# Toeplitz rows on ScalarE's DMA queue, the first tile's gates ahead of late weights, and an earlier norm chain for the second tile

## The chip, the cores and the metric

The kernel runs on the 8 cores of one Trainium2 chip. Each core computes one sequence of the batch with the same program, and no data go between cores. The metric is the device time of one execution in microseconds (us), which is that of the slowest core. On each core five instruction queues run side by side and meet in semaphores only: TensorE (PE) for matmuls, VectorE (DVE), ScalarE (ACT), GpSimd (POOL), and SyncE (SP), which here issues all DMAs.

## The reference

One decoder layer on x of 256 tokens by 256 features and a context of the same size, each in float32:

```python
x = layernorm(x + ssm(x))                 # layer norm, input projection, decay convolution, gate, output projection
x = layernorm(x + xattn(x, ctx, ctx))     # 8 heads of 32, mLSTM style
x = layernorm(x + moe(x))                 # 6 experts, top 2, and one shared expert
# ssm: x_mean[t] = sum over u<=t of A_mean[t-u] * B_proj[u], A_mean[j] = mean over d of exp(j * log_A[d])
# xattn: ig, fg = gate_in @ w + b; F = cumsum(log_sigmoid(fg)); log_D = F[s] - F[t] + ig[t] for t <= s
#   D = exp(log_D - max); C = (q k / sqrt(32)) * D; h = C / max(|sum C|, exp(-max)) @ v, then a norm per head
# moe: top 2 of sigmoid(x @ gate_w + gate_b), y = sum_e ge[e] * (silu(x w1) * (x w3)) @ w2, plus the shared one
```

## The kernel before

The 256 tokens are two tiles of 128 (T = 2), the 256 features two chunks (KC = 2). No loop over data is left to a scheduler: each engine's program is a hand-written list of calls, and a step runs when it is the next on its engine and its semaphores have come. So the order of the calls is the order of the work.

**Start.** SP (lines 282 to 317) issues loads in this order: col, x, win, sw, the zero pad of arev, wc, row, raw[0]. It then waits for the decay means (s_dmean), stores them to the scratch tensor arev in DRAM, waits for that store and the pad, and loads two sets of Toeplitz rows from arev (toep, 256 KB each). Behind these come wout, cx_t, raw[1], ctb, four pieces of kbd (after POOL has cleared it), and, after a wait for both toep, raw[2] to raw[6]. raw[e] holds the three weight matrices of expert e (0 is the shared one), 768 KB; there are four slots, so raw[4] to raw[6] wait until POOL has done with the expert four before. The convolution with the decays is 16 small matmuls (line 1086), eight for each toep half. It also needs the windows xwin, which ScalarE (L476) and VectorE (L696) copy. Behind it come the select and spread steps (L703 to L708), the mix (L1104), the gate ybuf (L713), the output projection (L1111) and the statistics of layer norm 1 (L718).

**Weights in two parts.** Matmuls in float32r take each weight as a high part wh, rounded by ScalarE (`expert_hi`, L467, 128x512), and a low part wl = raw - wh, by POOL (`expert_lo`, L385, two 128x256 operations for one part). `expert_hi(e, parts)` and `expert_lo(e, parts)` do parts 0 and 1 (the two up matrices) and 2 (down). The list LOWS has the order in which POOL does them, and tells what a waiter counts.

**Power.** The reciprocal roots of the norms are powers on POOL: `rsqrt(n, t)` (L354) for layer norm n and tile t, `head_scale(t)` (L393) for the head norm, `router_exp(t)` (L398) for the router's sigmoid. In POOL's list (L400 on) stand `expert_lo(0)`, `expert_lo(1, (0,))`, `rsqrt(1, 0)`, `rsqrt(1, 1)`, then the products norm_diag and the router's parts, and vc.

**Gates and scores.** x1, the result of layer norm 1, is turned on TensorE (`turn_x1`, L1130), copied by ScalarE to q_t (`copy_q`, L488), and multiplied for the gates (`gates`, L1137). `forget_exp` (L492), `forget_ln`, and on VectorE `log_forget`, `cumulate`, `gate` and `running_max` make the running gate and maximum of a tile; `gate_hi`, `gate_lo`, `max_hi`, `max_lo` split both. The scores come in six units (`scores(u)`, L1146), UNITS = (tile, key tile, parity): units 0 and 1 for tile 0, 2 to 5 for tile 1. `log_decays(u)` (L1157 to L1162) builds the exponent matrix, ScalarE's `decay(u)` takes its exponential, VectorE's `weigh(u)` (L777) multiplies it with the scores, `numerators(u)` (L1176, L1179) sums with vc.

**Head norm and norm 2.** `turn_sums`, `turn_numerators`, `sum_squares` on TensorE, `largest_norm` to `variance` and `scale_heads` (L827), `residual2`, `spread2`, `mean_variance`, `add_eps` on VectorE, `rsqrt(2, t)` on POOL, `normalise(2, t)` (L626), then `turn2(t)`, `x2_hi` (ScalarE) and `x2_lo` (VectorE), and the router's `logits(t)`.

**Experts.** ITEMS has the 14 pairs (expert, tile) in order; tile 1's first is item 5. Item i goes through `up(i)` (L1246 to L1250, TensorE, six matmuls of 512 columns), `silu(i)` (ScalarE), `hidden(i)` (VectorE; L890 with the router's share), `turn_hidden(i)` (L1258), `hidden_hi(i)` (L553, ScalarE, hh), `hidden_lo(i)` (L896, VectorE, hl) and `down(i)` (L1271 to L1273). hh and hl have two buffers before. From item 7 on TensorE's list is a loop of up(i), down(i - 3), turn_hidden(i - 1). The last layer norm and two stores end the program.

Of the kernel before, what the change touches and what calls it, by code (L numbers as in the profile page):

```python
# [72 lines left out]
def build(nc, x, ctx, ctx_t, cols, rows, smallw, win_t, wc_t, wout_t, moe_w, out):  # L73
# [109 lines left out]
    hh = sb("hh", [P, 2, KC, P], F32R)  # L183
    hl = sb("hl", [P, 2, KC, P], F32R)
# [30 lines left out]
    def turned(banks, t):  # L215

        return ps[:, banks[t], 0:S].rearrange("p (c n) -> p c n", c=KC)
# [60 lines left out]
    with nc.Block() as block:  # L278

        @block.sync  # L280
        def _(sp):
# [5 lines left out]
            sp.dma_start(arev[S:].rearrange("(i j) s -> i (j s)", i=NS), zpad[:]).then_inc(s_pad, 16)  # L287
            sp.dma_start(wc[:], wc_t).then_inc(s_wc, 16)
            sp.dma_start(row[:], rows.partition_broadcast(P)).then_inc(s_row, 16)
            sp.dma_start(raw[:, 0], moe_w[0]).then_inc(s_raw[0], 16)  # L290

            sp.wait_ge(s_dmean, 1)
            sp.dma_start(arev[0:S].rearrange("(i j) s -> i j s", j=PW), decay_rows[:]).then_inc(s_arev, 16)
            sp.wait_ge(s_arev, 16)
            sp.wait_ge(s_pad, 16)
            for i in range(2):
                sp.dma_start(toep[:, i], bass.AP(arev.tensor, (1 - i) * P * NS, [[NS, P], [NS, BR], [1, NS]]))\
                    .then_inc(s_toep[i], 16)
            sp.dma_start(wout[:], wout_t).then_inc(s_wout, 16)
            sp.dma_start(cx_t[:], ctx_t.rearrange("(c p) n -> p c n", p=P)).then_inc(s_cxt, 16)  # L300
            sp.dma_start(raw[:, 1], moe_w[1]).then_inc(s_raw[1], 16)
            sp.dma_start(ctb[:], ctx.rearrange("(t p) d -> p t d", p=P)).then_inc(s_ctb, 16)
# [5 lines left out]
            for i in range(2):  # L308
                sp.wait_ge(s_toep[i], 16)
# [11 lines left out]
        def _(pool):  # L321
# [78 lines left out]
            expert_lo(0)  # L400
            expert_lo(1, (0,))
            rsqrt(1, 0)
            rsqrt(1, 1)
# [7 lines left out]
            gp.tensor_tensor(wr2[:, :, 1, :], wr, wr2[:, :, 0, :].bitcast(F32), ALU.subtract).then_inc(s_wr, 1)  # L411
            pool.wait_ge(s_vm, 1)
# [10 lines left out]
            expert_lo(4, (0,))  # L423
            head_scale(1)
            expert_lo(4, (1,))
            expert_lo(2, (2,))
            rsqrt(2, 1)
            expert_lo(3, (2,))
            expert_lo(4, (2,))
            router_exp(1)  # L430
            for e in range(5, NE + 1):
                expert_lo(e)
# [4 lines left out]
        def _(act):  # L437
# [6 lines left out]
            for c in range(KC):  # L444
                for k in range(2):
# [12 lines left out]
                          scale=col[:, C_LNG + 1:C_LNG + 2]).then_inc(s_xta, 1)  # L458
            sc.preload_act_table(ACT.Silu)
# [9 lines left out]

# [79 lines left out]
            def hidden_hi(i):  # L549
                act.wait_ge(s_ht, i + 1)  # L550
                if i >= 2:
                    act.wait_ge(s_dn, i - 1)
# [845 lines left out]
```

## Time and profile before

| what | value |
|---|---|
| median of 3 runs | 96.34 us (96.25 to 96.71) |
| profiled execution | 96.44 us |
| its slowest core, 3, first to last instruction | 94.7 us |
| spans of cores 0 to 7 | 93.1, 92.0, 92.0, 94.7, 93.8, 92.3, 91.7, 91.4 us |
| TensorE busy | 78.4 us (83%) |
| VectorE, ScalarE, POOL busy | 53.4, 42.3, 46.9 us |
| mean granted TensorE clock, cores 0 to 7 | 0.950, 0.959, 0.954, 0.943, 0.944, 0.956, 0.959, 0.981 |

A profile is one execution, seen on one core; times on it start at that core's first instruction. A busy share is an average over stages that have different limits, so the stages are read one by one. "<-" behind a row names what ended the idle time of its engine. The granted clock is the share of full speed (2.4 GHz) that the chip gave TensorE; 0.50 is its other level, 1.2 GHz.

### The profile page before, as it was taken

The numbers are of one execution on the slowest core, as the hardware profiler recorded it, in microseconds if no ns is written. First come the engines' busy times: TensorE is split into PE (matmuls) and PEld (weight loads), VectorE is DVE, ScalarE is ACT, GpSimd is POOL, SyncE is SP. The second block draws the span as 40 slices with busy tenths as digits, with TensorE's granted clock in tenths as the row PEclk, the third lists the DMA queues.
The fourth block names the chain that finished last, engine by engine and source line by source line (L and its number), as shares of the span: only waits on it lengthen the run. The fifth ranks groups of instructions, "written<-read, shape, count | busy, mean of one in ns | idle before, by whom it ended". The sixth has DMA issues, their size and how long they took to land.

```text
span 94.7 us, 1599 instructions; the slowest of 8 cores (91.4 to 94.7 us)
## 1 busy us (share of the span) xinstructions
PE 78.4 (83%) x523; PEld 62.7 (66%) x523; DVE 53.4 (56%) x164; ACT 42.3 (45%) x98; POOL 46.9 (49%) x93
## 2 busy tenths in 40 slices
PE   4997992998054999599999999976999999999820
PEld 1362780785043999389877788755868888887710
DVE  3698556453070850877773786495497533333570
ACT  5392759801514641443798141244169333333100
POOL 5326494380874089500291759755879970000040
PEclk9999999999955558999999999999999999999998
DMA  0799619799995100800000000082000000000003
GB/s 9 140 262 324 254 19 250 202 301 267 281 384 240 70 0 8 324 0 0 3 7 0 0 0 7 0 226 106 0 0 0 0 0 10 0 0 0 0 0 111
DMA packets 3656, 9.01 MB, mean 95 GB/s; under 512 B 560, under 2 KB 1984, under 8 KB 3648
## 3 DMA queue, kind: packets, MB, share of 16 engines
q1 hardware_dynamic: 3648, 8.91, 30.4%
q8 instruction: 4, 0.07, 0.3%
q14 instruction: 4, 0.03, 0.1%
HBM read 8.63 MB, written 0.28 MB: 94 GB/s over the span
## 4 chain that ended last, share of the span: by engine, by line
PE 53%; DMA 18%; DVE 12%; SPq 5%; issue 4%; ACT 4%; POOLq 1%; POOL 1%; DVEq 0%; ACTq 0%
DMA raw<-in_moe_w 12%; PE ps L1146 8%; PE ps L1246 7%; PE ps L1250 6%; PE ps L1247 6%; DMA arev<-decay_rows 4%; PE ps L1258 3%; SPq L306 3%; PE ps L1271 2%; PE ps L1176 2%; DMA col<-in_cols 2%; PE ps L1273 2%; PE ps L1272 2%; PE ps L1162 2%; PE ps L1157 2%
## 5 line engine op out<-in xcount | busy, mean ns | idle before, releaser
L385 POOL TENSOR_TENSOR wl<-raw,wh 128x256 fp32r<-128x256 f32 x42 | 29.6, 738 | 12.1 <-ACT wh L467 7.7
L354 POOL TENSOR_TENSOR rstd<-rstd,minus_half 128x1 f32<-128x1 f32 x8 | 4.4, 554 | 25.5 <-DVE rstd L622 25.4
L467 ACT ACTIVATE wh<-raw 128x512 fp32r<-128x512 f32 x21 | 12.3, 624 | 8.2 <-DMA raw<-in_moe_w 8.2
L1246 PE MATMUL ps<-wh,xh 128*128 128x512 f32 x28 | 12.1, 434 | 0.0
L1247 PE MATMUL ps<-wl,xh 128*128 128x512 f32 x28 | 11.0, 394 | 0.0
L547 ACT ACTIVATE sil<-ps 128x256 f32<-128x256 f32 x14 | 5.4, 384 | 11.0 <-PE ps L1250 11.0
L890 DVE SCALAR_TENSOR_TENSOR hbuf<-sil,ge,ps 128x256 f32<-128x256 f32 x12 | 5.8, 480 | 6.5 <-ACT sil L547 6.4
L553 ACT ACTIVATE hh<-ps 128x256 fp32r<-128x256 f32 x14 | 5.4, 385 | 8.9 <-PE ps L1258 8.0
L896 DVE TENSOR_TENSOR hl<-ps,hh 128x256 fp32r<-128x256 f32 x14 | 5.9, 422 | 5.4 <-ACT hh L553 5.3
L1250 PE MATMUL ps<-wh,xl 128*128 128x512 f32 x28 | 8.8, 396 | 0.0
L1271 PE MATMUL ps<-wh,hh 128*128 128x256 f32 x28 | 8.2, 294 | 0.3 <-DVE hl L896 0.3
L1146 PE MATMUL ps<-q_t,kbd 128*128 128x128 f32 x48 | 8.2, 342 | 0.0
L1146 PEld LDWEIGHTS ps<-q_t,kbd 128*128 128x128 f32 x48 | 7.9, 258 | 0.2 <-DVE g L749 0.2
L1272 PE MATMUL ps<-wh,hl 128*128 128x256 f32 x28 | 7.9, 281 | 0.0
L1273 PE MATMUL ps<-wl,hh 128*128 128x256 f32 x28 | 7.9, 280 | 0.0
L1006 PE MATMUL ps<-still 128*128 128x512 bf16 x15 | 5.6, 530 | 1.3 <-DVE still L629 1.3
L1258 PE MATMUL ps<-ident,hbuf 128*128 128x128 f32 x28 | 5.6, 280 | 1.0 <-DVE hbuf L890 0.7
L1246 PEld LDWEIGHTS ps<-wh,xh 128*128 128x128 f32 x28 | 5.3, 188 | 1.4 <-issue 0.7
L515 ACT ACTIVATE dec<-ps 128x512 f32<-128x512 f32 x6 | 3.6, 597 | 5.6 <-PE ps L1162 5.4
L1250 PEld LDWEIGHTS ps<-wh,xl 128*128 128x128 f32 x28 | 5.3, 188 | 1.2
L1271 PEld LDWEIGHTS ps<-wh,hh 128*128 128x128 f32 x28 | 5.3, 189 | 1.1 <-issue 0.7
L777 DVE SCALAR_TENSOR_TENSOR cmat<-ps,dec 128x512 f32<-128x512 f32 x6 | 3.9, 679 | 3.6 <-ACT dec L515 3.6
(191 smaller groups left out, 164.9 us busy)
## 6 DMA issues: line engine op xcount, KB each, us to landing
raw<-in_moe_w SPq DMA_DIRECT2D x7, 768.0 KB, 8.5
win<-in_win_t SPq DMA_DIRECT2D x1, 512.0 KB, 6.2
toep<-arev SPq DMA_DIRECT2D x2, 256.0 KB, 3.1
sw<-in_smallw SPq DMA_DIRECT2D x1, 334.0 KB, 6.6
row<-in_rows SPq DMA_DIRECT2D x1, 259.0 KB, 7.2
x_tm<-in_x SPq DMA_DIRECT2D x1, 256.0 KB, 4.2
wout<-in_wout_t SPq DMA_DIRECT2D x1, 256.0 KB, 4.6
cx_t<-in_ctx_t SPq DMA_DIRECT2D x1, 256.0 KB, 6.0
```

Of the source, the lines that this page charges most:

```text
L385: ins = gp.tensor_tensor(wl[e][:, m, c], raw[:, e % RAW_SLOTS, m, c], wh[e][:, m, c].bitcast(F32), ALU.subtract)
L467: sc.activation(wh[e][:, m], raw[:, e % RAW_SLOTS, m], ACT.Copy).then_inc(s_wh, 1)
L890: ins = v.scalar_tensor_tensor(hbuf[:, i % 2, :], sil[:, i % 2, :], ge[:, t, e - 1:e], b, ALU.mult, ALU.mult)
L896: v.tensor_tensor(hl[:, i % 2], turned(HIDDEN, i % 2), hh[:, i % 2].bitcast(F32), ALU.subtract).then_inc(s_hl, 1)
L1146: last_ = te.matmul(ps[:, SCORES[u], i * P:(i + 1) * P], kbd[:, hg, hi_, k * P:(k + 1) * P], q_t[:, hg, t * P:(t + 1) * P], start=True, st ...
L1246: te.matmul(o, xh[:, c, tile], wh[e][:, 0:2, c, :], start=c == 0, stop=False)
L1247: te.matmul(o, xh[:, c, tile], wl[e][:, 0:2, c, :], start=False, stop=False)
L1250: last_ = te.matmul(o, xl[:, c, tile], wh[e][:, 0:2, c, :], start=False, stop=c == KC - 1)
L1258: last_ = te.transpose(turned(HIDDEN, i % 2)[:, f, :], hbuf[:, i % 2, f * P:(f + 1) * P], ident[:])
L1271: te.matmul(o, hh[:, i % 2, f], wh[e][:, 2, f, :], start=False, stop=False)
L1272: te.matmul(o, hl[:, i % 2, f], wh[e][:, 2, f, :], start=False, stop=False)
L1273: last_ = te.matmul(o, hh[:, i % 2, f], wl[e][:, 2, f, :], start=False, stop=e == NE and f == KC - 1)
```

## The change

SP no longer waits for the decay means. raw[0] is issued ahead of wc and row; wout, cx_t, ctb and raw[1] follow at once, then the four pieces of kbd, then raw[2] and the rest. ScalarE issues the store of the decay means behind its xt copy, and the two loads of Toeplitz rows behind xp_t, after a wait for the store and the pad, ahead of its first expert part. POOL does norm_diag and the router's parts first, then `expert_lo(0)`, `rsqrt(1, 0)`, `expert_lo(1, (0,))`, `rsqrt(1, 1)`. The mean of the values (vsum, vmean) moves on VectorE ahead of layer norm 1. On ScalarE, tile 0's forget steps and splits stand ahead of tile 1's and of expert 2, and expert parts move back; on TensorE, scores(0) follows gates(0), and scores(5) follows the log decays. `weigh(1)` stands ahead of tile 1's scan. In the expert stage `scale_heads(1)` and the norm chain of tile 1 move ahead of `hidden_lo(1)`, hidden(3) and down(2); hh and hl get a third buffer; POOL waits for tile 1's norm before parts 2 of experts 3 and 4, and for tile 1's rank before expert 5; and TensorE's loop does two downs at item 9 and one item closer from there.

```diff
     hbuf = sb("hbuf", [P, 2, D])
-    hh = sb("hh", [P, 2, KC, P], F32R)
-    hl = sb("hl", [P, 2, KC, P], F32R)
+    hh = sb("hh", [P, 3, KC, P], F32R)
+    hl = sb("hl", [P, 3, KC, P], F32R)
     nlg, pe_, ge = (sb(n, [P, T, NE]) for n in ("nlg", "pe_", "ge"))
...
             sp.dma_start(arev[S:].rearrange("(i j) s -> i (j s)", i=NS), zpad[:]).then_inc(s_pad, 16)
+            sp.dma_start(raw[:, 0], moe_w[0]).then_inc(s_raw[0], 16)
             sp.dma_start(wc[:], wc_t).then_inc(s_wc, 16)
             sp.dma_start(row[:], rows.partition_broadcast(P)).then_inc(s_row, 16)
-            sp.dma_start(raw[:, 0], moe_w[0]).then_inc(s_raw[0], 16)
-
-            sp.wait_ge(s_dmean, 1)
-            sp.dma_start(arev[0:S].rearrange("(i j) s -> i j s", j=PW), decay_rows[:]).then_inc(s_arev, 16)
-            sp.wait_ge(s_arev, 16)
-            sp.wait_ge(s_pad, 16)
-            for i in range(2):
-                sp.dma_start(toep[:, i], bass.AP(arev.tensor, (1 - i) * P * NS, [[NS, P], [NS, BR], [1, NS]]))\
-                    .then_inc(s_toep[i], 16)
             sp.dma_start(wout[:], wout_t).then_inc(s_wout, 16)
             sp.dma_start(cx_t[:], ctx_t.rearrange("(c p) n -> p c n", p=P)).then_inc(s_cxt, 16)
+            sp.dma_start(ctb[:], ctx.rearrange("(t p) d -> p t d", p=P)).then_inc(s_ctb, 16)
             sp.dma_start(raw[:, 1], moe_w[1]).then_inc(s_raw[1], 16)
-            sp.dma_start(ctb[:], ctx.rearrange("(t p) d -> p t d", p=P)).then_inc(s_ctb, 16)
             cxv = ctx_t.rearrange("(c h p) n -> p c h n", h=HG, p=DH)
...
-            for i in range(2):
-                sp.wait_ge(s_toep[i], 16)
             for e in range(2, NE + 1):
...
-            expert_lo(0)
-            expert_lo(1, (0,))
-            rsqrt(1, 0)
-            rsqrt(1, 1)
             pool.wait_ge(s_e, 2)
...
             gp.tensor_tensor(wr2[:, :, 1, :], wr, wr2[:, :, 0, :].bitcast(F32), ALU.subtract).then_inc(s_wr, 1)
+            expert_lo(0)
+            rsqrt(1, 0)
+            expert_lo(1, (0,))
+            rsqrt(1, 1)
             pool.wait_ge(s_vm, 1)
...
             router_exp(0)
-            expert_lo(4, (0,))
+            expert_lo(4, (0, 1))
             head_scale(1)
-            expert_lo(4, (1,))
             expert_lo(2, (2,))
             rsqrt(2, 1)
+            pool.wait_ge(ln[2]["normed"], 2)
             expert_lo(3, (2,))
...
             router_exp(1)
+            pool.wait_ge(s_gate[1], 8)
             for e in range(5, NE + 1):
...
                           scale=col[:, C_LNG + 1:C_LNG + 2]).then_inc(s_xta, 1)
+            act.wait_ge(s_dmean, 1)
+            act.dma_start(arev[0:S].rearrange("(i j) s -> i j s", j=PW), decay_rows[:]).then_inc(s_arev, 16)
             sc.preload_act_table(ACT.Silu)
...
+            act.wait_ge(s_arev, 16)
+            act.wait_ge(s_pad, 16)
+            for i in range(2):
+                act.dma_start(toep[:, i], bass.AP(arev.tensor, (1 - i) * P * NS, [[NS, P], [NS, BR], [1, NS]]))\
+                    .then_inc(s_toep[i], 16)
             expert_hi(0, (0,))
...
                 act.wait_ge(s_ht, i + 1)
-                if i >= 2:
-                    act.wait_ge(s_dn, i - 1)
-                sc.activation(hh[:, i % 2], turned(HIDDEN, i % 2),
+                if i >= 3:
+                    act.wait_ge(s_dn, i - 2)
+                sc.activation(hh[:, i % 3], turned(HIDDEN, i % 2),
                               ACT.Copy).then_inc(s_hh, 1)
...
             copy_q(0)
-            expert_hi(2, (0,))
-            copy_q(1)
             act.wait_ge(s_fbias, 1)
...
             forget_ln(0)
+            copy_q(1)
+            gate_hi(0)
+            max_hi(0)
             forget_exp(1)
             forget_ln(1)
-            gate_hi(0)
-            max_hi(0)
-            expert_hi(2, (1, 2))
             decay(0)
...
             exp_max(0)
+            expert_hi(2, (0,))
             copy_exp_max(0)
+            expert_hi(2, (1,))
             gate_hi(1)
...
             max_hi(1)
-            expert_hi(3, (0,))
+            expert_hi(2, (2,))
             head_guess()
...
             decay(3)
+            expert_hi(3, (0,))
+            decay(4)
             expert_hi(3, (1,))
-            decay(4)
-            expert_hi(3, (2,))
             x2_hi(0)
...
             copy_exp_max(1)
+            expert_hi(3, (2,))
             expert_hi(4, (0,))
...
             silu(4)
+            x2_hi(1)
             hidden_hi(3)
-            x2_hi(1)
             expert_hi(4, (2,))
...
                 v.tensor_tensor(ybuf[:, c, :], ps[:, MIX[c], 0:S], z_t[:, c, :], ALU.mult).then_inc(s_y, 1)
+            dve.wait_ge(s_ctb, 16)
+            v.tensor_reduce(vsum[:], ctb[:].rearrange("p t (h d) -> p t h d", h=NH), X, ALU.add).then_inc(s_vs, 1)
+            dve.wait_ge(s_vs, 1)
+            v.tensor_scalar(vmean[:], vsum[:], 1.0 / DH, None, ALU.mult).then_inc(s_vm, 1)
...
                 dve.wait_ge(s_hh, i + 1)
-                v.tensor_tensor(hl[:, i % 2], turned(HIDDEN, i % 2),
-                                hh[:, i % 2].bitcast(F32), ALU.subtract).then_inc(s_hl, 1)
+                v.tensor_tensor(hl[:, i % 3], turned(HIDDEN, i % 2),
+                                hh[:, i % 3].bitcast(F32), ALU.subtract).then_inc(s_hl, 1)
...
             normalise1(1)
-            dve.wait_ge(s_ctb, 16)
-            v.tensor_reduce(vsum[:], ctb[:].rearrange("p t (h d) -> p t h d", h=NH), X, ALU.add).then_inc(s_vs, 1)
-            dve.wait_ge(s_vs, 1)
-            v.tensor_scalar(vmean[:], vsum[:], 1.0 / DH, None, ALU.mult).then_inc(s_vm, 1)
...
             weigh(0)
+            weigh(1)
             cumulate(1)
-            weigh(1)
             gate(1)
+            copy_num(0)
             gate_lo(1)
-            copy_num(0)
             running_max(1)
...
             hidden(2)
-            hidden_lo(1)
             scale_heads(1)
...
             add_eps(2, 1)
+            hidden_lo(1)
+            normalise(2, 1, r2, acc)
             hidden(3)
             hidden_lo(2)
-            normalise(2, 1, r2, acc)
             hidden(4)
+            x2_lo(1)
             hidden_lo(3)
-            x2_lo(1)
             begin1()
...
                 for f in range(KC):
-                    te.matmul(o, hh[:, i % 2, f], wh[e][:, 2, f, :], start=False, stop=False)
-                    te.matmul(o, hl[:, i % 2, f], wh[e][:, 2, f, :], start=False, stop=False)
-                    last_ = te.matmul(o, hh[:, i % 2, f], wl[e][:, 2, f, :], start=False,
+                    te.matmul(o, hh[:, i % 3, f], wh[e][:, 2, f, :], start=False, stop=False)
+                    te.matmul(o, hl[:, i % 3, f], wh[e][:, 2, f, :], start=False, stop=False)
+                    last_ = te.matmul(o, hh[:, i % 3, f], wl[e][:, 2, f, :], start=False,
                                       stop=e == NE and f == KC - 1)
...
             gates(0)
-            turn_x1(1)
-            gates(1)
             pe.wait_ge(s_kbd, 16 * HG)
             scores(0)
+            turn_x1(1)
             scores(1)
-            pe.wait_ge(s_row_step[0], 4)
-            scores(5)
+            gates(1)
             pe.wait_ge(s_hones, 1)
...
             log_decays(1)
+            pe.wait_ge(s_row_step[0], 4)
+            scores(5)
             pe.wait_ge(s_vc, 1)
...
             down(1)
+            turn2(1)
             turn_hidden(3)
             down(2)
-            turn2(1)
             turn_hidden(4)
...
             up(6)
-            for i in range(7, len(ITEMS)):
+            last = len(ITEMS) - 1
+            for i in range(7, last):
                 up(i)
-                down(i - 3)
+                if i < 10:
+                    down(i - 3)
+                if i >= 9:
+                    down(i - 2)
                 turn_hidden(i - 1)
-            last = len(ITEMS) - 1
+            up(last)
+            turn_hidden(last - 1)
+            down(last - 2)
             turn_hidden(last)
-            down(last - 2)
             down(last - 1)
```

## Rows read from the trace of the kernel before

**Rows 1.** The page: its heading, and the group of the low parts (part 5).
```profile
span 94.7 us, 1599 instructions; the slowest of 8 cores (91.4 to 94.7 us)
...
L385 POOL TENSOR_TENSOR wl<-raw,wh 128x256 fp32r<-128x256 f32 x42 | 29.6, 738 | 12.1 <-ACT wh L467 7.7
```

**Rows 2.** Windows of core 3: stretch and length, busy per engine, clock, DMA.
```profile
1.00:12.00 11.00, 9.85 (x42) 5.46 (x43) 7.87 (x31) 6.60 (x13) 5.44 (x31) 1.00 0.74 213
12.00:14.00 2.00, 2.00 (x13) 1.73 (x12) 1.04 (x5) 1.16 (x3) 2.00 (x4) 1.00 0.01 5
14.00:29.00 15.00, 9.49 (x58) 6.84 (x56) 6.71 (x19) 6.43 (x14) 7.99 (x15) 0.90 0.94 280
```

**Rows 3.** Timeline of core 3, TensorE: start, us, instruction; the first of three stages.
```profile
36.29 0.48 PE L1157 MATMUL ps<-head_ones,gh 128*128 128x512 f32 x1
...
49.03 0.47 PE L1246 MATMUL ps<-wh,xh 128*128 128x512 f32 x1
...
66.45 0.58 PE L1246 MATMUL ps<-wh,xh 128*128 128x512 f32 x1
```

**Rows 4.** The list of the cores, one of them.
```profile
core 0: 93.1 us, clock 0.950
```

**Rows 5.** Timeline of core 0: rows' second half, statistics, gates, up(0).
```profile
19.45 0.66 PE L1086 MATMUL ps<-toep,xwin 128*32 128x128 f32 x8 [3.20 <-DMA toep<-arev]
...
26.59 0.43 DVE L718 BATCH_NORM_STATS2 stats<-ps 128x6 f32<-128x256 f32 x1 [1.46 <-PE ps L1111]
...
29.84 0.68 PE L1137 MATMUL ps<-q_t,sw 128*104 128x128 f32 x4 [0.47 <-ACT q_t L488]
...
47.43 0.47 PE L1246 MATMUL ps<-wh,xh 128*128 128x512 f32 x1
```

**Rows 6.** Timeline of core 3: tile 0's variance, and its power.
```profile
21.50 0.15 DVE L622 TENSOR_SCALAR rstd<-mv 128x1 f32<-128x1 f32 x1
...
25.33 0.55 POOL L354 TENSOR_TENSOR rstd<-rstd,minus_half 128x1 f32<-128x1 f32 x1
```

**Rows 7.** Timeline of core 3, ScalarE: the high parts of experts 1 and 2.
```profile
23.25 1.67 ACT L467 ACTIVATE wh<-raw 128x512 fp32r<-128x512 f32 x3 [4.72 <-DMA raw<-in_moe_w]
...
29.57 0.63 ACT L467 ACTIVATE wh<-raw 128x512 fp32r<-128x512 f32 x1 [1.95 <-DMA raw<-in_moe_w]
```

**Rows 8.** The chain that ended last, core 3: start, us, what; the score units.
```profile
31.71 4.83 PE ps L1146 x24
```

**Rows 9.** Timeline of core 7: gates, tile 0's forget_exp, first decay matrix.
```profile
28.05 0.69 PE L1137 MATMUL ps<-q_t,sw 128*104 128x128 f32 x4 [0.47 <-ACT q_t L488]
...
29.27 0.35 ACT L492 ACTIVATE fe<-ps,minus_fbias 40x128 f32<-40x128 f32 x1
...
32.55 0.48 PE L1157 MATMUL ps<-head_ones,gh 128*128 128x512 f32 x1
```

**Rows 10.** Timeline of core 3: rows' second half, and statistics.
```profile
16.62 0.43 PE L1086 MATMUL ps<-toep,xwin 128*32 128x128 f32 x8 [0.17 <-DMA toep<-arev]
...
20.81 0.43 DVE L718 BATCH_NORM_STATS2 stats<-ps 128x6 f32<-128x256 f32 x1 [0.92 <-PE ps L1111]
```

**Rows 11.** Timeline of core 3, SP: issues of the store and the rows.
```profile
9.17 0.32 SPq L293 DMA_DIRECT2D arev<-decay_rows  x1
12.93 0.80 SPq L297 DMA_DIRECT2D toep<-arev  x2
```

**Rows 12.** Timeline of core 3: tile 1's head power, hidden(2), head scale, normalise.
```profile
56.44 1.65 POOL L393 TENSOR_TENSOR rr<-var,minus_halves 128x8 f32<-128x8 f32 x1 [1.10 <-DVE var L809]
...
58.20 0.48 DVE L890 SCALAR_TENSOR_TENSOR hbuf<-sil,ge,ps 128x256 f32<-128x256 f32 x1 [0.18 <-ACT sil L547]
...
60.85 0.41 DVE L827 TENSOR_TENSOR hn<-ps,rr 128x256 f32<-128x256 f32 x1
...
63.26 0.81 DVE L626 TENSOR_SCALAR acc<-r,mv,rstd 128x256 f32<-128x256 f32 x1
```

**Rows 13.** Timeline of core 3, TensorE: the last down.
```profile
89.50 0.36 PE L1271 MATMUL ps<-wh,hh 128*128 128x256 f32 x1 [0.34 <-DVE hl L896]
```

## The prediction

> **What bounds the kernel now.** I read the page first: the profiled core is core 3, 94.7 us [rows 1]. Over 14 to 29 us TensorE is busy for 9.49 of 15 us, with a mean granted clock of 0.90 [rows 2]: something starves it there. The run was 96.44 us, so 1.74 us lie around the span; the median of the three runs is 96.34, so I sum against the span and add 1.74.
>
> Then a cut into stages, by the first instruction of each on TensorE. On core 3 the first decay matrix (L1157) starts at 36.29, the first expert product, up(0), at 49.03, up(5) at 66.45 [rows 3]. The end is 94.7, so the stages are 36.3 + 12.7 + 17.4 + 28.3. On core 0 up(0) is at 47.43 and the end at 93.1 [rows 4, 5]: the distance from up(0) to the end is 45.7 on both cores. So all spread between cores is made ahead of up(0), and each part of the change can be priced on its stage alone.
>
> What holds stage one on core 3 is a chain of late weights. The variance of layer norm 1, tile 0, is there at 21.65, but its power on POOL starts at 25.33 [rows 6], since POOL first waits for expert 1's split, whose ScalarE half starts at 23.25 when its load lands [rows 7]. ScalarE then waits for expert 2's load until 29.57 between the two q copies [rows 7], so tile 1's copy and, behind it, tile 0's forget gate steps stand still. TensorE has little to do, its clock falls to the 1.2 GHz level, and the three score units take 4.83 us, longer than core 7 needs at full clock from its gates to its decays (4.50) [rows 8, 9].
>
> Core 0 loses stage one elsewhere: its second half of Toeplitz rows is waited for until 19.45, against 16.62 on core 3 [rows 5, 10]. Then statistics start at 26.59, that is 7.1 us after the rows, against 4.2 on core 3 (20.81) [rows 5, 10]: TensorE had idled 3.2 us before the rows came, and ran at the low level after. So there are two bounds, and the change must beat both, as the slowest core counts.
>
> **The change, part by part.**
>
> *Rows and store on ScalarE's queue.* SP issues the store at 9.17 and the two row loads at 12.93 [rows 11]. The store stands in a queue behind 2.3 MB, and everything after it waits on SP: from 12 to 14 us the DMA engines move 5 GB/s, against 213 before and 280 in the fifteen us after [rows 2]. That idle stretch is filled by the change. Its price is that the rows, which loaded on an empty queue in 3.7 us (12.93 to 16.62), now share the engines with the loads of wout, context and expert 1. ScalarE issues the store at about 9.5, after its xt activation; landing took 3.8 us before (9.17 to 12.93). I take 3.0, so the rows are issued at about 12.5 at best and 13.3 at worst. Two row issues cost SP 0.80 us and the store 0.32 [rows 11]; on ScalarE the same 1.1 us stand ahead of its first split and its six window copies. They delay the windows, which the convolution needs too, to about 16 us; that is covered as long as the rows land later. Uncovered it costs up to 1.1.
> When do the rows land? Lower bound: 3.7 us after the issue as before, 16.2. Upper bound: they get nothing until all that SP has queued is through. By 12 us 2.3 MB have moved; what remains (wout, two context loads, expert 1, keys, experts 2 and 3) is 3.3 MB, with the rows 3.8 MB, which at 280 GB/s [rows 2] is 13.7 us more: 26. In between, the nearest rows are the slow case of before: core 0, 19.45 [rows 5, 10], whose rows also competed with what was issued behind them. I take 18.8 on the slowest core, near that row, since the issue comes a little earlier. TensorE then idles about as long as on core 0, 3.2 us in the last wait alone, so I take the clock as fallen on that core, and 6.3 us from rows to statistics, between 4.2 and 7.1, nearer to the slow one: 25.1.
> The trace shows the store small and slow behind a full queue; the Trainium skill ("DMA: Bandwidth & Descriptors", Issuing engines are not separate DMA queues) says that DMAs of all issuing engines run on the same 16 engines and interleave, and that spreading them saves only the issuing time. By that rule no bandwidth is won, and the gain is only in the stretch at 5 GB/s; that agrees with rows that land no sooner than now. The same page (Queues, rings and completion order) says that each DMA engine takes turns between the queues at packet granularity; by that the upper bound of 26 would be out of reach, and the sum stays below 95.
>
> *Power, gates and scores ahead.* POOL does norm_diag and the router's parts before expert 0's split, while it waits for ScalarE's half, so they cost nothing; uncovered they are less than one split, two operations of 0.74 [rows 1]. The value mean on VectorE, an estimate of 0.9 for 128x512 by the 0.43 of a 128x256 statistics pass, goes into the 1.46 us it waits for the output projection [rows 5]; uncovered, it delays both tiles by that. Then the power of tile 0 waits for nothing but expert 0's split, whose data come before the variance. On core 0, where POOL was already free, 3.25 us pass from statistics (26.59) to the gates (29.84) [rows 5]; that is the price for the new order. The power of tile 1 still waits for expert 1's first split, as the q copies do for all of expert 1's; expert 1 is now issued ahead of the decay mean instead of behind the rows. All to its end is 3.8 MB, with the rows 4.3, and I add 0.5 as an estimate for engines that run ahead; less 2.3 by 12 us this is 8.9 us at 280 GB/s [rows 2], so 20.9, against 23.25 now [rows 7]: in time on a slow core, up to 0.5 us late on a quick one.
> From gates to the first decay matrix, core 7 at full clock takes 4.50 (28.05 to 32.55), of which 0.53 is forget_exp waiting behind tile 1's q copy, from the end of the gates at 28.74 to 29.27 [rows 9]. That wait goes: 3.95. Scores no longer bind: at full clock two units and tile 1's transposes and gates fit into it. At the low clock a unit takes 1.61 us (4.83 by 3 [rows 8]); two units, two sets of gates and a turn of transposes are then about 6.1, and 2.1 us come on top; I take no such clock there, since TensorE works without a long wait from the rows on. So the first decay matrix on the slowest core is at 25.1 + 3.25 + 3.95 = 32.3, against 36.3: 4.0 gained. On a quick core (rows at 16.5) it is 27.9.
>
> *From there to up(0).* weigh(1) goes ahead of tile 1's scan, a step of about the 0.43 of the statistics pass [rows 5]; between nothing and that reaches head scale and norm 2, and I take 0.3. 12.7 becomes 12.4. The ScalarE halves of experts 2 and 3 move behind steps of the chain; three operations of expert 2 and two of expert 3 keep a distance of several us to their first use, so nothing.
>
> *From up(0) to up(5).* VectorE finishes hidden(2) at 58.68, and starts tile 1's head scale only at 60.85, behind hidden_lo(1) [rows 12], which waits for ScalarE, TensorE and their products. The change puts the norm chain first. Its next limit is POOL's head power: 56.44 plus 1.65 before [rows 12], now behind one more split of two operations, 1.48 [rows 1]. Its ScalarE half comes late enough that POOL starts it near 56.0, so the power ends about 59.1. The chain starts 1.8 us earlier; the normalise at 63.26 [rows 12] comes at 61.5, and turn2(1) stands before turn_hidden(3) and down(2) on TensorE, which has room: the logits wait falls. I take 1.7: 17.4 becomes 15.7. Bound below: if POOL's power is late by another split, 0.4.
>
> *The rest.* down(13) starts at 89.50 after waiting for its low part [rows 13]; with a third hidden buffer and one down moved ahead of up(13) the tail idles some 0.3 less. Against it, POOL's split of expert 5 now waits for tile 1's rank; the four operations that up(8) needs take 3.0 us [rows 1], and three ups lie between. By my count they end as up(8) comes, so nothing, and plus 0.5 as bound. I take 28.0 for 28.3.
>
> Sum: 32.3 + 12.4 + 15.7 + 28.0 = 88.4, and 1.74 is 90.1. I say **90.0**.
>
> **The rivals.**
> *Quick rows everywhere.* On no core do the rows land after 17, as on core 3 now [rows 10]. Stage one is 28.0 to 28.5, the clock stays up, and the time is 28.2 + 56.1 + 1.7 = 86.0. For it: the stretch idle now moves 0.56 MB of what is queued ahead. Against it: core 0's rows were late even on an empty queue.
> *A small share.* The rows get a third of the engines or less and land at 20.5 to 23. With 6.3 to 7.1 to statistics, the first decay matrix is at 34.0 to 37.3, and the time 91.8 to 95. For it: expert 1 is queued in large pieces just then. This gives back the whole of part two.
> *Starved rows (slower).* SP's queue goes first until it is empty. Rows at 26, statistics at 33.1, first decay matrix 40.3, time 98.1. It decides from 24.2 us on: there 24.2 + 7.1 + 7.2 + 56.1 + 1.7 = 96.3. Nothing on the trace excludes it, as only one queue is in use; that SP must wait for POOL's memsets before it issues the keys, and so has a gap in its queue, speaks against it.
> By the rule of the Trainium skill on issuing engines (above) the outcome lies in the small-share case or my forecast, as SP's loads still fill the idle stretch.
> *The middle order does nothing*: POOL's power late, 1.3 us lost: 91.4, inside the range.
>
> **How the numbers follow.** Forecast (88 to 91.7): 0.50. Quick rows, 86: 0.23. Small share, 91.8 to 95: 0.20. Starved rows: 0.04. Other causes that leave it within 0.5 percent: 0.03. Range 85.5 to 94.5. A measurement of this kernel tells about 0.5 percent from no change. Faster 0.93, same 0.02, slower 0.05.
>
> **What would show it.** DMA with no slice near 0 before 25 us. The second half of the convolution's matmuls starting at 16 to 17 for the quick case, 18 to 19.5 for mine, with the granted clock at the low level after it; over 20.5 for the small share. POOL's power of norm 1 starting within 0.2 us of its variance. No low clock during the scores. First decay matrix at 32 on the slowest core and at 28 on a quick one. up(0) to up(5) 15.7, up(5) to end 28.0. The prediction is wrong if the rows' landing leaves 16 to 20.5, or if expert 1's load lands after 23 and holds the q copies.

## The result, and the profile after

The changed kernel takes 98.22 us (median of 4 runs, 97.82 to 98.56), against 96.30 (4 runs) of the kernel before on the same chip: ratio 1.020, 95% interval 1.014 to 1.026. It is slower, by 1.4 to 2.6 percent; 90.0 was forecast. In some executions the cores of one half of the chip are granted a lower clock than the others, or the time lies well above the quickest of the same kernel: the ratios leave such runs out, but all four runs of v4, five of the six of v6 and the profiled executions of v3 to v6 are of that kind, so what only these show is given as a reading and not as shown.

Every core was slower ahead of up(0) and quicker behind it: from up(0) to the end it is 43.7 to 43.8 us on all eight cores, where it was 45.6 to 45.7. The profiled execution is that of core 0, the slowest. From the page of the changed kernel: the heading; the slices' granted clock, DMA share and GB/s (one slice is 2.41 us); the queues; the chain; three groups of part 5; one line of part 6.
```profile
span 96.5 us, 1599 instructions; the slowest of 8 cores (92.9 to 96.5 us)
...
PEclk9999999855555799999999999999999999999995
DMA  0899998898560000004400000008100000000003
GB/s 11 139 252 301 351 337 298 187 284 329 189 252 5 10 0 0 0 0 138 192 0 7 0 0 0 0 7 265 61 0 0 0 0 0 10 0 0 0 0 109
...
q1 hardware_dynamic: 3328, 8.37, 27.3%
q10 hardware_dynamic: 320, 0.54, 2.3%
...
PE 62%; DMA 20%; DVE 9%; ACT 3%; issue 2%; POOLq 1%; POOL 1%; ACTq 0%; DVEq 0%
...
L375 POOL TENSOR_TENSOR wl<-raw,wh 128x256 fp32r<-128x256 f32 x42 | 30.2, 747 | 10.8 <-ACT wh L460 5.3
...
L460 ACT ACTIVATE wh<-raw 128x512 fp32r<-128x512 f32 x21 | 12.2, 623 | 4.4 <-DMA arev<-decay_rows 4.4
...
L1085 PE MATMUL ps<-toep,xwin 128*32 128x128 f32 x16 | 1.3, 420 | 11.4 <-DMA toep<-arev 11.4
...
toep<-arev ACTq DMA_DIRECT2D x2, 256.0 KB, 10.0
```
The stretch that moved 5 GB/s [rows 2] is indeed filled: no slice between 2.4 and 29 us is under 139. But the rows on ScalarE's queue (q10) take 10.0 us from issue to landing, and the convolution's matmuls wait 11.4 us. The same line of the kernel before, on its core 3, has 3.1:
```profile
toep<-arev SPq DMA_DIRECT2D x2, 256.0 KB, 3.1
```
The split of the weights no longer waits for a load of an expert, as [rows 7] did twice; its one wait, 4.4 us, is for the store. TensorE has nothing to do from 14.3 us until the rows come; the low level, 1.2 GHz, is granted from 19 us, in that wait, to 32 us.

Timelines of core 0, changed kernel: start, us, instruction, and in brackets the idle time and what ended it.
```profile
9.19 0.34 ACTq L451 DMA_DIRECT2D arev<-decay_rows  x1
...
14.89 0.83 ACTq L466 DMA_DIRECT2D toep<-arev  x2
15.77 0.63 ACT L460 ACTIVATE wh<-raw 128x512 fp32r<-128x512 f32 x1 [4.43 <-DMA arev<-decay_rows]
16.42 1.76 ACT L474 ACTIVATE xwin<-ps,dt_mean 64x32 f32<-64x32 f32 x6
...
23.95 0.66 PE L1085 MATMUL ps<-toep,xwin 128*32 128x128 f32 x8 [9.61 <-DMA toep<-arev]
26.38 0.66 PE L1085 MATMUL ps<-toep,xwin 128*32 128x128 f32 x8 [1.77 <-DMA toep<-arev]
...
33.42 0.43 DVE L721 BATCH_NORM_STATS2 stats<-ps 128x6 f32<-128x256 f32 x1 [0.56 <-PE ps L1110]
34.10 0.15 DVE L621 TENSOR_SCALAR rstd<-mv 128x1 f32<-128x1 f32 x1
...
34.34 0.55 POOL L344 TENSOR_TENSOR rstd<-rstd,minus_half 128x1 f32<-128x1 f32 x1 [10.51 <-DVE rstd L621]
...
36.67 0.69 PE L1136 MATMUL ps<-q_t,sw 128*104 128x128 f32 x4 [0.47 <-ACT q_t L486]
...
40.30 0.47 PE L1156 MATMUL ps<-head_ones,gh 128*128 128x512 f32 x1 [0.49 <-DVE gh L764]
...
52.72 0.47 PE L1245 MATMUL ps<-wh,xh 128*128 128x512 f32 x1
...
68.28 0.58 PE L1245 MATMUL ps<-wh,xh 128*128 128x512 f32 x1
```
These answer to [rows 3, 5, 6, 9 and 11]. The store, issued at 9.19, holds ScalarE until 14.89; the rows' halves come at 23.95 and 26.38; from there on the steps have the forecast's lengths within 0.3 us, but for the first, from rows to statistics, which is 0.7 us longer. The power starts 0.1 us after its variance (34.25), where 3.7 us passed [rows 6].

### The profile page after: what moved, and what is told of

It reads as the page before. It is cut to its first block, busy times and chain, and to the rows that moved or that the text cites. A ratio compares the mean times of both kernels' runs of the same rounds, so it can differ in the third digit from the quotient of the medians.

```text
span 96.5 us, 1599 instructions; the slowest of 8 cores (92.9 to 96.5 us)
## 1 busy us (share of the span) xinstructions
PE 77.2 (80%) x523; PEld 61.5 (64%) x523; DVE 52.6 (55%) x164; ACT 42.0 (44%) x98; POOL 47.8 (49%) x93
## 4 chain that ended last, share of the span: by engine, by line
PE 62%; DMA 20%; DVE 9%; ACT 3%; issue 2%; POOLq 1%; POOL 1%; ACTq 0%; DVEq 0%
DMA toep<-arev 11%; PE ps L1245 7%; PE ps L1249 7%; PE ps L1246 7%; DMA arev<-decay_rows 6%; PE ps L1145 4%; PE ps L1257 3%; PE ps L1175 3%; PE ps L1270 3%; PE ps L1161 2%; PE ps L1272 2%; PE ps L1271 2%; DMA col<-in_cols 2%; PE ps L1156 2%; PE ps L1092 2%
## 5 line engine op out<-in xcount | busy, mean ns | idle before, releaser
L375 POOL TENSOR_TENSOR wl<-raw,wh 128x256 fp32r<-128x256 f32 x42 | 30.2, 747 | 10.8 <-ACT wh L460 5.3
L460 ACT ACTIVATE wh<-raw 128x512 fp32r<-128x512 f32 x21 | 12.2, 623 | 4.4 <-DMA arev<-decay_rows 4.4
L1245 PE MATMUL ps<-wh,xh 128*128 128x512 f32 x28 | 12.2, 435 | 0.0
L1085 PE MATMUL ps<-toep,xwin 128*32 128x128 f32 x16 | 1.3, 420 | 11.4 <-DMA toep<-arev 11.4
L1085 PEld LDWEIGHTS ps<-toep,xwin 128*32 128x32 f32 x16 | 0.4, 141 | 12.2 <-issue 10.0
L486 ACT ACTIVATE q_t<-ps 128x256 f32<-128x256 f32 x2 | 0.8, 384 | 13.5 <-PE ps L1129 13.5
L1145 PE MATMUL ps<-q_t,kbd 128*128 128x128 f32 x48 | 6.4, 280 | 0.0
```

The source lines that it names most:

```text
L375: ins = gp.tensor_tensor(wl[e][:, m, c], raw[:, e % RAW_SLOTS, m, c], wh[e][:, m, c].bitcast(F32), ALU.subtract)
L460: sc.activation(wh[e][:, m], raw[:, e % RAW_SLOTS, m], ACT.Copy).then_inc(s_wh, 1)
L1145: last_ = te.matmul(ps[:, SCORES[u], i * P:(i + 1) * P], kbd[:, hg, hi_, k * P:(k + 1) * P], q_t[:, hg, t * P:(t + 1) * P], start=True, st ...
L1245: te.matmul(o, xh[:, c, tile], wh[e][:, 0:2, c, :], start=c == 0, stop=False)
```

## The experiments

In short, per version: time against the kernel before (95% interval), then over the eight profiled cores the start of the second half of the convolution (the rows' landing, or ScalarE's windows where these are last) and of the first decay matrix.
```
version                          us     ratio (interval)      rows        decay
before                           96.3   1                     15.3-19.5   32.6-36.3
changed                          98.22  1.020 (1.014-1.026)   23.4-26.5   36.7-40.3
e1 store and rows on SP          91.61  0.955 (0.949-0.960)   15.4-17.8   30.9-33.7
e2 only the queue part          102.05  1.060 (1.053-1.067)   24.7-27.2   39.1-41.3
e3 SP holds before expert 2      92.74  0.965 (0.959-0.970)   19.0-20.6   31.8-34.4
e4 SP holds before wout          92.60  0.965 (0.958-0.972)   15.4-16.9   32.1-34.2
v1 SP holds before expert 1      90.75  0.932 (0.927-0.938)   17.3-19.4   29.3-32.6
v2 same, sums of context later   91.34  0.937 (0.927-0.946)   16.8-18.3   29.5-33.3
e5 experts in 256 KB pieces      96.46  0.995 (0.991-0.998)   22.7-25.3   35.7-38.2
e6 rows as one load              99.08  1.019 (1.011-1.028)   23.1-27.8   36.8-41.9
v3 as e1, context ahead          89.58  0.930 (0.924-0.936)   15.3-18.4   28.7-31.2
v4 rows on SP, store ScalarE     92.73  0.961 (0.953-0.969)   16.9-23.3   28.6-36.2
v5 as v3, loads behind store     91.31  0.936 (0.929-0.943)   16.3-21.7   28.3-35.3
v6 as v5, SP holds               89.61  none                  17.1-18.5   29.7-32.6
```
The kernel before read 96.3 to 97.2 beside the different groups of runs; the ratios take that out.

**e1: the change without its queue part.** SP's block is the one of before, with store and rows in it; the rest is the change.
```diff
+            sp.wait_ge(s_dmean, 1)
+            sp.dma_start(arev[0:S]..., decay_rows[:]).then_inc(s_arev, 16)
...
-            act.dma_start(arev[0:S]..., decay_rows[:]).then_inc(s_arev, 16)
```


> The changed kernel with the store and the rows back on SP and SP's list as before; all the rest of the change kept. Theory (the rows are late because SP's loads share the engines with them): the second half of the rows lands at 15.3 to 19.5 us again, the stages behind it stay at 12.4, 15.6 and 28.2, and the first decay matrix of the slowest core comes at 33 to 34, so 91.4 us (90.5 to 92.5). Rival (the rest of the change costs part of the loss, as its order leaves something late): 94 or more, with another wait ahead of the first decay matrix.

91.61 us: 4.7 gained. So the reordering is worth that, and the queue part, on top of it, costs 6.6. On core 3 one wait was new, since the sums of the context now stand ahead of the statistics on VectorE. e1, core 3, VectorE, then TensorE:
```profile
23.99 0.69 DVE L717 TENSOR_REDUCE vsum<-ctb 128x16 f32<-128x512 f32 x1 [5.05 <-DMA ctb<-in_ctx]
...
26.89 0.44 PE L1132 MATMUL ps<-ident,x 128*128 128x128 f32 x2 [4.31 <-DVE x L628]
...
28.77 1.92 PE L1148 MATMUL ps<-q_t,kbd 128*128 128x128 f32 x8
```
VectorE waits 5.05 us for a load behind expert 1; TensorE idled 4.3 and, at a granted clock of 0.50 from 28 to 31 us, ran the score unit in 1.92, not the 1.06 of the changed kernel.

**e2: only the queue part**, on the kernel before.

> The kernel before with the queue part alone: store and rows on ScalarE, SP's list as in the change. Theory (sharing): second half of the rows at 23 to 26.5, first decay matrix at about 41, then 13.1, 17.4 and 28.3 as before, so 101.5 us (100 to 103). Rival (the loss comes from the other parts): within 2 us of the kernel before.

102.05: the same mechanism without the gain, rows at 24.7 or later on every core, and 4.50 us from gates to decays as in [rows 9].

**e3 and e4: SP waits for the rows** before it queues more: ahead of expert 2 (e3), or already ahead of wout (e4).
```diff
+            for i in range(2):
+                sp.wait_ge(s_toep[i], 16)
             for e in range(2, NE + 1):
```


> The changed kernel, but SP waits for both row loads before it issues expert 2 and what follows, as before. Theory (sharing): of SP's loads only the rest of expert 1 and the keys compete, 0.6 MB; the second half lands at 19.5 to 22 instead of 23.4 to 26.5, time 90.5 to 93.5. Rival (ScalarE's queue is slow by itself, or its wait for the store is the cost): rows at 23 or later and 97 to 98.5 us.

> The changed kernel, but SP waits for both row loads already before wout, so that the rows load from ScalarE's queue with nothing beside them. Theory (sharing): they land within 4.5 us of their issue, at 16 to 18; wout, context and expert 1 then come late, expert 1 at about 25 to 27, and hold the q copies; 90 to 93 us. Rival (ScalarE's queue is slow by itself): the rows take over 7 us from their issue and the time is over 95.

The rows stay on ScalarE's queue in both and both are quick: 92.7 and 92.6. In e4, core 0, they are issued at 12.37 and the convolution runs as soon as the windows are there. TensorE, then ScalarE:
```profile
15.77 0.99 PE L1087 MATMUL ps<-toep,xwin 128*32 128x128 f32 x16 [1.50 <-ACT xwin L476]
...
26.00 1.67 ACT L462 ACTIVATE wh<-raw 128x512 fp32r<-128x512 f32 x3 [7.00 <-DMA raw<-in_moe_w]
27.57 0.36 ACT L488 ACTIVATE q_t<-ps 128x256 f32<-128x256 f32 x1
```
So that queue is not slow: with nothing of SP's beside them the rows land in 3.1 us on core 0 (2.9 to 3.5 over the cores); with what was still queued in e3, in 5.0 (4.4 to 5.6); in the changed kernel, in 10.0 (7.4 to 10.0). Of the 6.6 us between e1 and the changed kernel, the hold of e3 alone gives 5.5 back. In e1, where the rows stand on SP's queue with wout, the context, expert 1 and the keys issued right behind them, they land in 2.8 to 3.5 us: what is already queued ahead on the other queue costs more than what comes behind on the same one. But a hold as early as in e4 makes the context and expert 1 late: VectorE waits 3.3 us for the context ahead of the statistics, and ScalarE 7 us for expert 1, ahead of the q copy. That gives the gain back.

**v1 and v2: the hold where it costs least.** In v1 it stands ahead of expert 1, behind all that is needed sooner; v2 also sends expert 1 ahead of the context and moves the context's sums back on VectorE.

> The kernel after, with SP's waits for both halves of the Toeplitz rows put behind the load of the token-major context, ahead of expert 1. Behind the rows' issue only what SP queued up to there is left, about 1.1 MB after expert 0, which goes at some 350 KB per us until about 14 us. Theory (the rows get a share while SP has work queued, and about 3 us alone): the rows are issued at 12.5 to 14, both halves there by 17.5, the context is no longer waited for by VectorE, statistics at 21 to 22.5, first decay matrix 29.5 to 31, time 86 to 89. Rival (what the hold takes off the rows it puts on expert 1, whose upper part the q copies queue behind on ScalarE): expert 1 after 24, q copies after 26, first decay matrix 33 or more, time 92 or more.

> As v1, but the waits stand one load earlier, ahead of expert 1, and expert 1 is sent ahead of the token-major context; the sums over the context's heads go back behind the second normalisation of tile 1 on VectorE, as in the kernel before. Theory: rows there by 16.5 to 17 (0.26 MB less beside them), statistics 20.5 to 22, expert 1 lands some 2 us earlier than in v1, the norm chain waits for nothing; time 85 to 88. If the sums' place (0.9 us of VectorE ahead of the statistics or not) and the order of these two loads matter nothing, it is within 0.5 us of v1.

v1: 90.75, v2: 91.34, too close to be told apart; both are over the times expected (86 to 89, and 85 to 88). v1's theory held for how long the rows take (2.9 to 3.7 us from issue to landing), but they were issued at 13.9 to 15.3, not 12.5 to 14, since the store took 4.7 to 5.7 us here too. So the convolution's second half began at 17.3 to 19.4 and the statistics at 22.5 to 25.8, later than expected, and on core 7 the last wait was no DMA's. The waits of v1, core 7:
```profile
ACT wh L462 <- DMA arev<-decay_rows: 4.4, 1, 4.4
...
PE ps L1087 <- ACT xwin L476: 3.9, 1, 3.9
```
ScalarE waits for the store, and its six windows stand behind that wait. The forecast named this cost; it was hidden only because the rows were later still. In v2 the gates-to-decay distance is 4.52 where v1 has 3.62: the 0.9 us of sums are on the chain there.

**e5 and e6: how the two queues share.** In e5 experts 1 to 6 (the text below says 1 to 8; there are six and the shared one) are sent as three loads of 256 KB with 2 KB descriptors, e6 reads the rows with one load of 0.5 MB.
```diff
-            sp.dma_start(raw[:, 1], moe_w[1]).then_inc(s_raw[1], 16)
+            for m in range(3):
+                sp.dma_start(raw[:, 1, m], moe_w[1, :, m]).then_inc(s_raw[1], 16)
```


> The kernel after, but experts 1 to 8 are each loaded by three DMAs of 256 KB with 2 KB descriptors in place of one of 768 KB with 6 KB descriptors; same bytes, same queue, same order. If the engines take turns between the queues by descriptor, a turn of SP's is now a third as long, the rows' share rises from a quarter to half: second half there at 19.5 to 21.5 in place of 24 to 26.4, time 93 to 95. If turns go by bytes or SP's backlog simply goes first, the rows land within 0.7 us of the kernel after and the time is within 1 us of its 98.2.

> The kernel after, but both halves of the Toeplitz rows are read by one DMA of 0.5 MB (256 descriptors of 2 KB) in place of two. If a turn is a descriptor or a run of bytes, nothing changes: 24 to 26.4 for the landing, time within 0.7 us of 98.2. If a turn is a whole DMA, or part of the 10 us is a cost of each DMA, the rows are there 2 us or more earlier and the time is 95 to 96.

e5: 96.46, by the ratios 2.4 us under the changed kernel. The second half came at 25.3 on the latest core, not 26.5, and 1.1 us earlier in the mean of the cores: neither the 4.5 or so that the one theory wanted, nor the nothing of the other. e6 gained nothing (99.08; its one load took 8.3 to 11.9 us), which speaks against a turn that is a whole load. The queues' packets tell more. Changed kernel, core 0, 18 to 20 us: packets, MB, share of the 16 engines' time:
```profile
q1 hardware_dynamic: 70, 0.30, 48.5%
q10 hardware_dynamic: 84, 0.15, 38.4%
```
e5, core 0, the same stretch, and its last packets of the rows, 22 to 24 us:
```profile
q10 hardware_dynamic: 135, 0.23, 61.6%
q1 hardware_dynamic: 182, 0.29, 43.7%
...
q1 hardware_dynamic: 356, 0.64, 91.4%
q10 hardware_dynamic: 6, 0.01, 1.1%
```
v1, core 0, 16 to 18 us, where the rows were alone:
```profile
q10 hardware_dynamic: 278, 0.50, 74.6%
```
In the changed kernel the rows get only 38 packets through from 16 to 18 us, against 270 of SP's queue, and then 84, 74 and 67 in the next stretches of 2 us, against 70, 88 and 104. So from 18 us on the two queues' packets go through in similar numbers, and the queue with the larger ones moves more bytes. A packet of the rows occupies an engine for 0.384 x 2 us x 16 / 84 = 146 ns beside SP's, and 86 ns alone. And the landing is that of the last packet: on core 0 of e5, all but 6 of 288 packets were through by 22 us, yet the second half was waited for until 23.39. Why these lag, and whether they are all one engine's, no run here shows.

**v3 to v6: towards a better kernel.** v3 is e1 with the context loaded ahead of expert 1; v4 leaves the store on ScalarE's queue and issues the rows from SP; v5 puts both context loads of v3 into the gap behind the store; v6 adds the hold ahead of expert 1.
```diff
             sp.dma_start(cx_t[:], ...).then_inc(s_cxt, 16)
-            sp.dma_start(raw[:, 1], moe_w[1]).then_inc(s_raw[1], 16)
             sp.dma_start(ctb[:], ...).then_inc(s_ctb, 16)
+            sp.dma_start(raw[:, 1], moe_w[1]).then_inc(s_raw[1], 16)
```


> The kernel of e1 (store and rows on SP's queue as before, all else as after), with the token-major context loaded ahead of expert 1 in place of behind it, since VectorE, whose sums over it now stand ahead of the statistics, waited 5 us for it in e1. Theory (landing of the rows plus 5.3 to 6 us of mixing and statistics, then 3.25 + 3.6 + 12.4 + 15.6 + 28.2): rows there at 15.5 to 18 as in e1, statistics 20.5 to 23.5, first decay matrix 27.5 to 30.5, spans 83.5 to 87, time 86 to 88.5. Rival (the queue's change alone is what costs, the wait for the context is covered by something else that is late, such as the q copies' weights): as e1, 91.6, statistics at 23.5 or later with another releaser.

> The kernel after, but with the store alone on ScalarE's queue; the rows are issued by SP, once the store has landed, behind the token-major context and ahead of expert 1. ScalarE doesn't wait for the store, so its windows are there by 15. Theory (in v1 the last 1 us of the start is ScalarE's wait for the store ahead of its windows): the rows are there at 17 to 18 and released by the DMA, not by the windows, statistics 22.5 to 24, time 87.5 to 90. Rival (the store beside SP's queue is the cost, not who waits for it): store lands at 14.5 to 15.2 as in v1, rows at 17.5 to 18.5, no gain on v1's 90.75.

> The kernel of v3 (store and rows on SP's queue, the rest of the change kept), with the two loads of the context moved into the gap in which SP waits for the store: they are issued right behind the store and ahead of that wait, where the 16 engines stood idle for 1 to 2 us in v3. Theory (loads that lie behind the store on its own queue don't delay it much; 0.5 MB fewer lie behind the rows): rows there at 15 to 17.5, no wait of VectorE for the context (1.5 us on core 3 of v3), q copies 0.5 to 1 us earlier, spans 83.5 to 86, time 86.5 to 88.5. Rival (what shares the engines delays the store, whichever queue it came from): store lands 1 to 2 us later, rows at 16.5 to 19, time 89.5 to 91.

> The kernel of v5, and SP waits for both halves of the rows ahead of expert 1, so that only the 0.26 MB of the output weights lies beside them. Theory (bytes queued beside or behind the rows draw out their landing on the slowest of the engines: 3.1 us with none, 5 with 0.6 MB, 10 with all): the cores' second halves are all there within 3.5 us of their issue, by 16.5, the spread between the cores under 1 us; expert 1 is issued 1.5 to 2.5 us later than in v5, its q copies at 25 to 26; time 87 to 89, within 1 us of v5. If what follows on the same queue doesn't delay the rows, only the later expert 1 is left and it is 1 to 2 us over v5.

v3 is the quickest with an interval, 89.58 (86 to 88.5 expected), 2.0 under e1, or 2.4 by the ratios; nothing tells it from v1 (the intervals overlap). Its span is as expected on six of the eight cores (83.5 to 87); core 6 loses in the rows again, although they are on SP's queue. v3, core 6, TensorE:
```profile
15.58 0.42 PE L1088 MATMUL ps<-toep,xwin 128*32 128x128 f32 x8 [0.98 <-DMA toep<-arev]
18.43 0.43 PE L1088 MATMUL ps<-toep,xwin 128*32 128x128 f32 x8 [2.42 <-DMA toep<-arev]
```
v4 and v5 went against their theories: every run of v4 is over the 90 and every run of v5 over the 88.5 expected. Where the time goes is a reading of one profiled execution each. In v4 the windows no longer wait, but the rows' landing spreads from 16.9 to 23.3 over the cores. In v5 the store itself is hardly slower (3.65 us in the mean of the cores, 3.33 in v3), but the rows behind it are, on half of the cores. The worst is core 4, SP, then TensorE:
```profile
9.47 0.32 SPq L293 DMA_DIRECT2D arev<-decay_rows  x1
...
14.03 0.81 SPq L299 DMA_DIRECT2D toep<-arev  x2
...
18.87 0.65 PE L1088 MATMUL ps<-toep,xwin 128*32 128x128 f32 x8 [4.28 <-DMA toep<-arev]
21.73 0.66 PE L1088 MATMUL ps<-toep,xwin 128*32 128x128 f32 x8 [2.21 <-DMA toep<-arev]
```
v6 takes expert 1 and all later loads from behind the rows, and the cores lie at 17.1 to 18.5, in place of 16.3 to 21.7. That is still not the "within 3.5 us of their issue, by 16.5" of its theory: they were issued at 12.2 to 13.4. It took 89.61 (88.02 to 90.45) against 91.31 of v5, and has no ratio. I read from the pair that loads behind the rows on the rows' own queue may draw out their landing too, but that is not shown; why it would do so on some cores only, and why a core in v3 and v5 is late that isn't in the next version, stays open.

## Why the prediction was wrong

**The stages by which it was cut: right.** All differences between cores still arise ahead of up(0).

**Rows and store on ScalarE's queue: the step that failed**, in three terms of the sum.
- *The store's landing, "I take 3.0" for the 3.8 of before.* It was 5.7 on core 0 (9.19 to 14.89). I took the 3.8 for a wait in SP's queue, which another queue would shorten. It is rather what the store takes when SP queues little or nothing more ahead of it: from issue to the rows' issue it was 3.5 us in the mean of the cores in e4, 3.4 in e1, and 5.2 to 6.3 in the changed kernel, e2, e3 and v1, where SP had loads queued all the while. The rows were issued at 14.9, not 12.5 to 13.3.
- *"I take 18.8 on the slowest core", near the late core of before.* It was 26.4. In the kernel of that row the rows stood ahead of the other loads on one queue, and SP held experts 2 and later until they had landed. The change drops both, and all of SP's loads up to expert 3 were queued beside the rows; the forecast gave the dropped hold no price outside its upper bound. e3 and e4 give the rows that were missing: on core 0, 3.1 us alone, 5.0 with the hold back ahead of expert 2, 10.0 without it. (The forecast also read core 0's row in two ways, as rows that "also competed with what was issued behind them" and as "late even on an empty queue"; why it was late stays open.)
- *Statistics 6.3 us later:* 7.0 at the low clock, 0.7 more; up to 7.1 had been named.

The bound of 26 stood in the text, and so did its rival, with a first decay matrix at 40.3 and 98.1 us. Measured were 40.30 and 98.22. What was wrong there was the chance of 0.04. That SP "has a gap in its queue" was no protection: on core 0 SP issued the keys at 13.27, and the rows came after that. The mechanism is not quite that rival's, and that the numbers meet to 0.1 us is partly luck: SP's queue does not go first until it is empty, the rows' packets went along with it about one for one from 18 us on, and SP's queue moved 0.7 MB more from 26 to 30 us, when the rows were there.

The Trainium skill ("DMA: Bandwidth & Descriptors", Issuing engines are not separate DMA queues) says that queues of different engines share the 16 engines; e2 bears that out, and by it alone no bandwidth could be won. The same page's rule of turns at packet granularity (Queues, rings and completion order) is neither borne out nor refuted by 84 packets against 70: by the page a packet is typically some 9 to 17 descriptors, and the profile counts 288 packets for the 256 descriptors of the rows, so these are not the page's packets. From the rule I concluded that 26 was out of reach, and core 0 landed at 26.38: turns alone say nothing on how many bytes the other queue moves in its turn, nor on how long a packet takes (146 against 86 ns here).

**Windows behind the issues: right as named**, "covered as long as the rows land later". v1 took the cover away and they were last.

**Power, gates, scores: right.** 3.25 us from statistics to gates (33.42 to 36.67); 3.63 from gates to the first decay matrix, 0.3 less than the 3.95 forecast; expert 1 no longer waited for. No low clock in the scores, 1.06 us a unit. Not foreseen: the context's sums were to go "into the 1.46 us" that VectorE waits; when the context is behind expert 1, as in e1, they bring a wait of 5 us with them.

**The rest: right.** 12.42 to up(0) for 12.4, 15.56 to up(5) for 15.7, 28.2 to the end for 28.0. The stages sum to 40.3 + 12.4 + 15.6 + 28.2 = 96.5, and 1.7 around them is 98.2. With the forecast's landing of 18.8 in place of 26.38 the sum is 90.6: nearly all that the time missed by is the rows' landing. The nearest runs to that landing, e3 (19.0 to 20.6), took 92.7.

## What to carry to other kernels

A load moved to another engine's queue isn't moved away from the first queue's load; it also loses what the one queue gave it, a place ahead of the later loads and their wait behind it. Before such a move, list all that will be queued on every queue when the load is issued, and hold back what is due later; a load which something waits for should meet as few bytes as possible. Place that hold by what is due next: ahead of wout it made the context and expert 1 late (92.6), ahead of expert 2 it left the rows late (92.7), ahead of expert 1 the kernel took 90.75, against 98.2 with none. The move itself gained nothing that is shown: with store and rows left on SP's queue and the context ahead of expert 1, v3 took 89.58. And when a bound found in the profile's own numbers gives the other sign, and only a plausible reason speaks against it, it deserves more than 4 in 100.

## What was unexpected

- The same 0.5 MB took 3.1 us alone, 5.0 beside part of SP's queue, and 10.0 beside all of it, on ScalarE's queue and on core 0 each time.
- The store, 16 KB, took 3.3 to 3.7 us in the mean of the cores wherever SP issued it, 3.5 from ScalarE's queue in e4, where SP held back everything from wout on, and 5.1 to 6.3 in all the other versions (7.6 on one core of e2).
- Smaller descriptors on the competing queue moved most of the packets early, but the landing by 1.1 us only in the mean of the cores; on core 0 the last 6 of 288 packets came late.
